# Attention rows of a macaron kernel put in the order k units, q units, next row's stack; row 0's preparation one block later in chunks 6 and 7; the last y transposed into another bank

## The chip, the core and the metric

One NeuronCore of a Trainium2 chip runs the whole program. The metric is the device time of one execution in microseconds, lower is better. The engines run their own instruction streams in program order and meet only at semaphores: TensorE (PE, with PEld for its weight loads), VectorE (DVE), ScalarE (ACT), GpSimd (POOL) and SyncE (SP, which issues the DMAs).

## What is computed

4096 tokens of 128 numbers pass through half a feed-forward block, a linear-attention block and half a feed-forward block again:

```python
x = x + 0.5 * ffn(layernorm(x))       # 16 experts, the best 4 by a grouped gate, and a shared one
x = x + attn(layernorm(x))
x = x + 0.5 * ffn(layernorm(x))

def attn(x):                          # x is 16 sequences of 256 tokens, 16 heads of 8
    q, k, v = heads(x @ w_qkv.T)
    q1 = exp(q @ rf.T / 8 - norm(q))  # 64 random features
    k1 = exp(k @ rf.T / 8 - norm(k))
    kv  = einsum('bhnf,bhnd->bhfd', k1, v)
    den = einsum('bhnf,bhf->bhn', q1, k1.sum(axis=2))
    out = einsum('bhnf,bhfd->bhnd', q1, kv) / (den + 1e-6)
    return merge(out) @ w_out.T + b_out
```

## The kernel before, in words

The program has three stages. `ffn(0, 0)` goes over 8 chunks of 512 tokens, each in 9 blocks of 128 hidden columns (`j` = 0 to 8). In a block TensorE makes the gate product of block `j + 1`, the up product of block `j` and the down product of block `j - 3`, each of three 512-column matmuls; ScalarE makes silu and the high part of the gated product, VectorE the gating and the routing of the next chunk, GpSimd the low part. Then `attention` goes over 16 rows of 256 tokens. Then `ffn(CHUNKS, LN_FFN2)` is the second feed-forward block. All data stay in SBUF.

The order on every engine is written out by hand, and each hand-over is a semaphore. The attention rows are pipelined: `row(a)` of each engine does the features of row `a`, finishes row `a - 1` and prepares rows `a + 1` and `a + 2`. TensorE's units in it, with short names used below:

- K0 to K3 (`k_unit`) and Q0 to Q3 (`q_unit`): the feature products of k and q into the two halves of the bank pair pG. A unit waits until ScalarE has taken the exponential of the unit two before it (`k_features`, `q_features`; eK0 to eQ3). K0 and K1 of a row are issued at the end of the row before. Each Q unit is two matmuls of 256 columns with two weight loads.
- KV0, KV1 (`kv_product`) and O (`o_product`, of row `a - 1`): matmuls with 32 weight columns, four side by side. O reads the q features of its row (exp_q, which is silu_g's memory) and kv_own, so it waits for eQ3 and for VectorE's `kv_mask` (KVM), and eQ0 of the next row waits for O.
- TO, TON, PROJ (`transpose_o`, `transpose_on`, `projection`): the end of row `a - 1`, through ScalarE's `o_copy` (OC), VectorE's `divide`, ScalarE's `on_copy` (ONC) and VectorE's `add_projection` (ADDP). `transpose_kv` (TKV) follows ScalarE's `kv_copy` (KVC).
- TX (`transpose_x`) of row `a + 2`, from VectorE's normalised xn into bank T2, which is the bank pY; QKV (`qkv_product`) of row `a + 2`, after ScalarE's `x_t_copy` (XT) and after the stack copies have emptied banks T0 and T1.
- TS2, TS3, TS0, TS1 (`transpose_stack`) of row `a + 1`: the stacked k (2 and 3) and q (0 and 1) parts, into T0 and T1. ScalarE copies 2 and 0 out (SC2, SC0), VectorE 3 and 1 (SC3, SC1). The stack holds the norms, which come by ScalarE's `qk_hi` (copy and square), VectorE's `squared_norms`, ScalarE's `norms` (a logarithm LN and an exponential NORM) and VectorE's `norm_parts` (NP).

In before TensorE's row is O, K2 and K3, TO, KV0, TS2 and TS3, Q0, TON, Q1, KV1, TX, Q2, PROJ, Q3, TS0 and TS1, TKV, K0 and K1 of the next row, QKV. ScalarE's is eK0, eK1, qk_hi twice, OC, LN, NORM, eK2, eK3, SC2, eQ0, ONC, eQ1, eQ2, KVC, XT, eQ3, SC0. `attention` loops over rows 2 to 11 and writes the others out.

What rows 0 and 1 need is made inside the first feed-forward block: statements `if at(f0, c, j, chunk, block)` put TX, QKV, the stack, the norms and their copies behind given blocks of chunks 6 (`CHUNKS - 2`) and 7. Row 0 also holds the last down product and the last `transpose_y`, which puts y into T2, after which `add_y` adds it to X. A wait on `ffn_x_done` stands between that and TX of row 2, since both use T2.

Of the kernel before, what the change touches and what calls it, by code (L numbers as in the profile page):

```python
# [86 lines left out]
def macaron_kernel(nc, x, wall, gate_k, gate_b, wqkv, wout, b_out, rft, pair_sel, norm_sel, out):  # L87
# [3 lines left out]
    with ExitStack() as ctx:  # L91
# [468 lines left out]
        def _(act):  # L560
# [65 lines left out]
            def ffn(f0, ln0):  # L626
                def chunk(c, prev, nxt, nxt2):
                    f = c + f0
                    n0, m0 = f * BLOCKS, f * PAIRS
                    for j in range(BLOCKS):  # L630
# [128 lines left out]
            def row(a, p):  # L759
# [24 lines left out]
                if has(a, 0):
                    q_features(a, 1)
                    q_features(a, 2)
                    kv_copy(a)
# [34 lines left out]
        def _(dve):  # L822
# [140 lines left out]
            def ffn(f0, ln0):  # L963
                def chunk(c, prev, nxt, nxt2):
# [184 lines left out]
            def row(a, p):  # L1149

                if has(a, 1):
# [15 lines left out]
                if first_row(a):  # L1167
                    add_y(CHUNKS - 1, CHUNKS - 1, T2)
                if has(a, 2):
                    ln_apply(a + (2 + LN_ATT), (a + 2) * BT, 2)  # L1170
                elif last(a + 1):
# [510 lines left out]
```

## Time and profile before

| what | value |
|---|---|
| median of 3 runs | 525.26 us (524.27 to 528.1) |
| the profiled execution, its own time | 527.23 us |
| span of that execution in the trace | 525.4 us, granted clock 0.992 of full |
| PE busy | 489.3 us (93% of the span) |
| PEld busy | 372.9 us (71%) |
| DVE busy | 397.5 us (76%) |
| ACT busy | 386.1 us (73%) |
| POOL busy | 282.7 us (54%) |
| attention rows, row 0's K2 to row 15's O | 196.85 to 341.29 us, with one more row behind |

The page counts a matmul as busy from its drawn start to a modelled end, so neighbouring matmuls overlap in the drawing, and a 93% busy PE is not a PE at its peak. A timeline row is a run of equal instructions: start, length, engine, line, operation, tiles, count, and in brackets the idle time before it with what ended it. The chain that ended last is 77% PE, 8% DVE, 5% issue, 5% ACT.

### The profile page before, as it was taken

The numbers are of one execution on the slowest core, as the hardware profiler recorded it, in microseconds if no ns is written. First come the engines' busy times: TensorE is split into PE (matmuls) and PEld (weight loads), VectorE is DVE, ScalarE is ACT, GpSimd is POOL, SyncE is SP. The second block draws the span as 40 slices with busy tenths as digits, with TensorE's granted clock in tenths as the row PEclk, the third lists the DMA queues.
The fourth block names the chain that finished last, engine by engine and source line by source line (L and its number), as shares of the span: only waits on it lengthen the run. The fifth ranks groups of instructions, "written<-read, shape, count | busy, mean of one in ns | idle before, by whom it ended". The sixth has DMA issues, their size and how long they took to land.

```text
span 525.4 us, 11666 instructions
## 1 busy us (share of the span) xinstructions
PE 489.3 (93%) x3152; PEld 372.9 (71%) x3152; DVE 397.5 (76%) x1195; ACT 386.1 (73%) x770; POOL 282.7 (54%) x316
## 2 busy tenths in 40 slices
PE   1799999999998998999999999987999999999995
PEld 0467778787776785776767767755778778778784
DVE  4587898988887765666667667777899898897854
ACT  4377877877854867888888888866787787876553
POOL 3576776676775552122122222645777676685563
PEclk9989999999998999999999999999999999999999
DMA  5086464273370700000000000007347256266261
GB/s 198 23 200 150 90 154 108 58 160 89 74 162 3 161 1 1 2 2 0 0 0 0 0 1 2 1 2 163 78 107 162 73 117 169 58 130 162 66 141 40
DMA packets 25600, 40.83 MB, mean 78 GB/s; under 512 B 3288, under 2 KB 8800, under 8 KB 25568
## 3 DMA queue, kind: packets, MB, share of 16 engines
q1 hardware_dynamic: 25136, 38.69, 31.4%
q10 hardware_dynamic: 432, 1.77, 0.9%
q8 instruction: 13, 0.21, 0.2%
q14 instruction: 19, 0.16, 0.1%
HBM read 37.83 MB, written 2.62 MB: 77 GB/s over the span
## 4 chain that ended last, share of the span: by engine, by line
PE 77%; DVE 8%; issue 5%; ACT 5%; POOL 2%; DMA 2%; POOLq 0%; SPq 0%; DVEq 0%; ACTq 0%
PE pG L1236 6%; PE pG L1237 5%; PE pG L1238 5%; PE pY L1236 5%; PE pY L1238 5%; PE pY L1237 5%; PE T L1450 5%; PE T L1435 4%; PE pU L1236 3%; PE pU L1237 3%; PE pU L1238 3%; PE pU L1501 3%; PE pU L1522 3%; PE pG L1487 3%; PE pC L1534 2%
## 5 line engine op out<-in xcount | busy, mean ns | idle before, releaser
L486 POOL TENSOR_TENSOR gated_lo<-gated,gated_hi 128x512 fp32r<-128x512 f32 x144 | 186.1, 1296 | 87.0 <-ACT gated_hi L568 86.7
L568 ACT ACTIVATE gated_hi<-gated 128x512 fp32r<-128x512 f32 x144 | 90.7, 630 | 66.7 <-DVE gated L986 65.9
L661 ACT ACTIVATE silu_g<-pG 128x512 f32<-128x512 f32 x128 | 75.6, 591 | 2.2 <-PE pG L1238 2.0
L980 DVE TENSOR_TENSOR pU<-pU,silu_g 128x512 f32<-128x512 f32 x80 | 55.9, 699 | 24.9 <-PE pU L1238 20.7
L1236 PE MATMUL pG<-x_hi,w_hi 128*128 (+1 forms) x144 | 65.9, 458 | 4.8 <-ACT silu_s L655 2.6
L986 DVE TENSOR_TENSOR gated<-pU,cw 128x512 f32<-128x512 f32 x80 | 55.3, 692 | 8.3 <-issue 3.3
L1236 PE MATMUL pY<-gated_hi,w_hi 128*128 128x512 f32 x144 | 57.0, 396 | 2.0 <-POOL gated_lo L486 2.0
L1237 PE MATMUL pG<-x_lo,w_hi 128*128 (+1 forms) x144 | 57.6, 400 | 0.0
L1238 PE MATMUL pG<-x_hi,w_lo 128*128 (+1 forms) x144 | 57.6, 400 | 0.0
L1238 PE MATMUL pY<-gated_hi,w_lo 128*128 128x512 f32 x144 | 56.4, 392 | 0.0
L1237 PE MATMUL pY<-gated_lo,w_hi 128*128 128x512 f32 x144 | 56.2, 390 | 0.0
L738 ACT ACTIVATE silu_g<-pG 128x512 f32<-128x512 f32 x64 | 38.5, 603 | 10.3 <-PE pG L1487 9.5
L531 POOL TENSOR_TENSOR X<-X,bout_rows 128x256 f32 (+1 forms) x16 | 11.7, 732 | 63.7 <-DVE X L1139 63.7
L1236 PEld LDWEIGHTS pG<-x_hi,w_hi 128*128 128x128 f32 x144 | 27.7, 192 | 17.5 <-issue 6.6
L1236 PE MATMUL pU<-x_hi,w_hi 128*128 (+1 forms) x96 | 38.4, 400 | 0.0
L1237 PE MATMUL pU<-x_lo,w_hi 128*128 (+1 forms) x96 | 38.1, 397 | 0.0
L1238 PE MATMUL pU<-x_hi,w_lo 128*128 (+1 forms) x96 | 37.9, 395 | 0.0
L980 DVE TENSOR_TENSOR pC<-pC,silu_g 128x512 f32<-128x512 f32 x48 | 33.4, 695 | 3.3 <-PE pC L1238 3.0
L731 ACT ACTIVATE exp_k<-pG 128x512 f32<-128x512 f32 x64 | 35.1, 609 | 0.0
L986 DVE TENSOR_TENSOR gated<-pC,cw 128x512 f32<-128x512 f32 x48 | 33.2, 692 | 1.6
L1236 PEld LDWEIGHTS pY<-gated_hi,w_hi 128*128 128x128 f32 x144 | 27.0, 188 | 9.6 <-POOL gated_lo L486 2.1
L524 POOL TENSOR_SCALAR stack<-stack 128x512 fp32r<-128x512 f32 x16 | 9.9, 622 | 41.4 <-ACT stack L568 40.7
(146 smaller groups left out, 1135.2 us busy)
## 6 DMA issues: line engine op xcount, KB each, us to landing
cw<-combine_rows SPq DMA_DIRECT2D x128, 256.0 KB, 5.6
X<-x_dram SPq DMA_DIRECT2D x8, 256.0 KB, 2.7
out_dram<-X SPq DMA_DIRECT2D x8, 256.0 KB, 2.1
exp_k<-wall_dram ACTq DMA_DIRECT2D x1, 576.0 KB, 4.6
silu_g<-wall_dram ACTq DMA_DIRECT2D x1, 576.0 KB, 6.1
gated<-wall_dram ACTq DMA_DIRECT2D x1, 576.0 KB, 7.9
combine_rows<-cwt SPq DMA_DIRECT2D x16, 32.0 KB, 1.8
wqkv_sb<-wqkv_dram SPq DMA_DIRECT2D x1, 192.0 KB, 6.8
```

Source lines behind the costliest of these rows:

```text
L486: nc.gpsimd.tensor_tensor(gated_lo[:, j % 3], gated[:, j % 3], gated_hi[:, j % 3].bitcast(F32), ALU.subtract).then_inc(gated_lo_done, 1)
L568: return nc.scalar.activation(o, i, ACT.Copy)
L661: nc.scalar.activation(silu_g[:, (j - 1) % 4], pG[:, j % 2], ACT.Silu).then_inc(silu_done, 1)
L731: nc.scalar.activation(exp_k[:, cols], pG[:, u % 2], ACT.Exp, scale=NF ** -0.5).then_inc(exp_done, 1)
L738: nc.scalar.activation(exp_q[:, u * CT:(u + 1) * CT], pG[:, u % 2], ACT.Exp, scale=NF ** -0.5).then_inc(exp_done, 1)
L980: tt(up, up, silu_g[:, (j - 1) % 4], ALU.mult).then_inc(s_used, 1)
L986: tt(gated[:, j % 3], up, factor, ALU.mult).then_inc(gated_done, 1)
L1236: nc.tensor.matmul(o, w_h, x_h, start=start, stop=False)
L1237: nc.tensor.matmul(o, w_h, x_l, start=False, stop=False)
L1238: return nc.tensor.matmul(o, w_l, x_h, start=False, stop=stop)
L1435: nc.tensor.matmul(qkv_bank(a, t)[:, 0:3 * H], x_t[:, t * P:(t + 1) * P], wqkv_sb[:], start=True, stop=True).then_inc(qkv_ready, 1)
L1450: last = nc.tensor.matmul(bank[0:STACK, i * BT + t * P:i * BT + (t + 1) * P], stack[:, 2 * QG * t + 2 * s + i, :], ident_r[:], start=True, ...
```

## The change

1. **Rows.** TensorE's row becomes K2 and K3, O, Q0, KV0, Q1, KV1, TO, Q2, TS2 and TS3, TX, Q3, TS0, TON, K0 of the next row, TS1, TKV, PROJ, K1 of the next row, QKV. ScalarE's and VectorE's rows follow: eK2 and eK3 come ahead of the norms, OC goes between LN and NORM, eQ0, eQ1 and KVC ahead of SC2, ONC and XT behind eQ3; VectorE's ADDP and KVM go to the end of the row.
2. **Q units** are one matmul of 512 columns over two groups of heads, in place of two of 256, with one weight load; `o_product` reads its columns from where they now lie.
3. **Chunks 6 and 7**: row 0's TX, QKV tiles and their copies stand one block later; the table change of ScalarE with LN and NORM moves from block 2 of chunk 7 to block 3; TS1 of row 0 goes behind K0 and K1. Row 2's normalisation moves from VectorE in row 0 to GpSimd in chunk 7.
4. **The last y** is transposed into pC in place of T2, and the wait for `ffn_x_done` goes from ahead of TX to ahead of row 0's TO.

```diff
@@ def q_unit(a, u) @@
-                for i in range(2):
-                    last = nc.tensor.matmul(pG[:, u % 2, i * BT:(i + 1) * BT], rf_r[:, i * P:(i + 1) * P],
-                                            qk_r[:, u, :], start=True, stop=True)
-                last.then_inc(feat_ready, 1)
+                groups, i = slice(2 * (u // 2), 2 * (u // 2) + 2), u % 2
+                nc.tensor.matmul(pG[:, u % 2], rf_r[:, i * P:(i + 1) * P],
+                                 qk_r[:, groups, :].rearrange("p g n -> p (g n)"), start=True,
+                                 stop=True).then_inc(feat_ready, 1)
@@ TensorE, chunk 6: one of the moved steps @@
-                        if at(f0, c, j, CHUNKS - 2, 6):
+                        if at(f0, c, j, CHUNKS - 2, 7):
                             pe.wait_ge(v_ready, 1)
                             qkv_tile(0, 1)
@@ VectorE, chunk 6 @@
-                        if at(f0, c, j, CHUNKS - 2, 5):
+                        if at(f0, c, j, CHUNKS - 2, 6):
                             qk_lo(0, 0)
                             v_copy(0, 0, 0)
@@ ScalarE, chunk 7 @@
-                        if at(f0, c, j, CHUNKS - 1, 2):
+                        if at(f0, c, j, CHUNKS - 1, 3):
                             nc.scalar.preload_act_table_set("natural_log_exp_and_others")
+                            norm_logs(0)
                             norms(0)
@@ GpSimd, chunk 7 @@
+                        if at(f0, c, j, CHUNKS - 1, 3):
+                            rstd_of(LN_ATT + 2, 2)
+                        if at(f0, c, j, CHUNKS - 1, 5):
+                            ln_apply(LN_ATT + 2, 2 * BT, 2)
@@ TensorE, row 0 @@
                 if first_row(a):
-                    transpose_y(CHUNKS - 1, T2)
-                    pe.wait_ge(ffn_x_done, CHUNKS)
+                    transpose_y(CHUNKS - 1, pC)
```

How the instructions stand. First TensorE in row 12, which is written out behind the loop (rows 2 to 11 read the same but for register instructions). Before, from K2 and K3 on (O stands ahead of them):

```order
L1478 MATMUL pG<-rf_r,qk_r 128x256 x4
L1534 MATMUL pC<-ident,o_sb 128x128 x4
L1501 MATMUL pU<-exp_k,v_ones 32x128 x8
L1450 MATMUL T<-ident_r,stack 104x128 x8
L1487 MATMUL pG<-qk_r,rf_r 128x256 x2
L1541 MATMUL pC<-ident,on 128x128 x2
L1487 MATMUL pG<-qk_r,rf_r 128x256 x2
L1501 MATMUL pU<-exp_k,v_ones 32x128 x8
L1244 MATMUL pY<-ident,xn 128x128 x2
L1487 MATMUL pG<-qk_r,rf_r 128x256 x2
L1547 MATMUL pC<-wout_sb,on_t 128x128 x2
L1487 MATMUL pG<-qk_r,rf_r 128x256 x2
```

The same stretch of the changed kernel, from K2 and K3 to TS0:

```order
L1475 MATMUL pG<-rf_r,qk_r 128x256 x4
L1520 MATMUL pU<-silu_g,kv_own 32x256 x8
L1484 MATMUL pG<-qk_r,rf_r 128x512
L1498 MATMUL pU<-exp_k,v_ones 32x128 x8
L1484 MATMUL pG<-qk_r,rf_r 128x512
L1498 MATMUL pU<-exp_k,v_ones 32x128 x8
L1534 MATMUL pC<-ident,o_sb 128x128 x4
L1484 MATMUL pG<-qk_r,rf_r 128x512
L1459 MATMUL T<-ident_r,stack 104x128 x8
L1252 MATMUL pY<-ident,xn 128x128 x2
L1484 MATMUL pG<-qk_r,rf_r 128x512
L1459 MATMUL T<-ident_r,stack 104x128 x4
```

O, Q0, KV0, Q1 and KV1 now stand between K3 and TO, and TS2 and TS3 stand four units later than they did.

Second, ScalarE in the same row. Before, from behind the second square of `qk_hi`:

```order
L568 ACTIVATE o_sb<-pU 128x512
L716 ACTIVATE ln_n<-n,norm_least 128x64
L718 ACTIVATE norm<-ln_n 128x64
L731 ACTIVATE exp_k<-pG 128x512 x2
L568 ACTIVATE qk_r<-T 104x512
L738 ACTIVATE silu_g<-pG 128x512
L568 ACTIVATE on_t<-pC 128x256
L738 ACTIVATE silu_g<-pG 128x512 x2
L568 ACTIVATE kv_t<-pU 128x256
L568 ACTIVATE x_t<-pY 128x256
L738 ACTIVATE silu_g<-pG 128x512
L568 ACTIVATE qk_r<-T 104x512
```

The changed kernel from the same place:

```order
L738 ACTIVATE exp_k<-pG 128x512 x2
L721 ACTIVATE ln_n<-n,norm_least 128x64
L572 ACTIVATE o_sb<-pU 128x512
L725 ACTIVATE norm<-ln_n 128x64
L745 ACTIVATE silu_g<-pG 128x512 x2
L572 ACTIVATE kv_t<-pU 128x256
L572 ACTIVATE qk_r<-T 104x512
L745 ACTIVATE silu_g<-pG 128x512 x2
L572 ACTIVATE on_t<-pC 128x256
L572 ACTIVATE x_t<-pY 128x256
L572 ACTIVATE qk_r<-T 104x512
```

The two exponentials of k stand first, SC2 (the first qk_r row) stands between the pairs of q exponentials, and ONC (on_t) and XT (x_t) behind both pairs.

Third, TensorE in row 0. Before, from KV0 to TKV:

```order
L1501 MATMUL pU<-exp_k,v_ones 32x128 x8
L1450 MATMUL T<-ident_r,stack 104x128 x8
L1487 MATMUL pG<-qk_r,rf_r 128x256 x4
L1501 MATMUL pU<-exp_k,v_ones 32x128 x8
L1276 MATMUL pY<-ident,y_sb 128x128 x4
L1244 MATMUL pY<-ident,xn 128x128 x2
L1487 MATMUL pG<-qk_r,rf_r 128x256 x4
L1450 MATMUL T<-ident_r,stack 104x128 x8
L1509 MATMUL pU<-ident,kv_t 128x128 x2
```

The changed kernel, from Q0 to Q3:

```order
L1484 MATMUL pG<-qk_r,rf_r 128x512
L1498 MATMUL pU<-exp_k,v_ones 32x128 x8
L1484 MATMUL pG<-qk_r,rf_r 128x512
L1498 MATMUL pU<-exp_k,v_ones 32x128 x8
L1484 MATMUL pG<-qk_r,rf_r 128x512
L1459 MATMUL T<-ident_r,stack 104x128 x8
L1284 MATMUL pC<-ident,y_sb 128x128 x4
L1252 MATMUL pY<-ident,xn 128x128 x2
L1484 MATMUL pG<-qk_r,rf_r 128x512
```

TS2 and TS3 (the row with stack) stand behind three Q units instead of ahead of all of them, and y goes to pC while x goes to pY.

## Rows read from the trace of the kernel before

**Rows 1.** Busy time by engine in three stretches, the granted clock after the engines
```profile
core 0: us, PE busy (x) PEld busy (x) DVE busy (x) ACT busy (x) POOL busy (x), PEclk, DMA share, GB/s
165.00:170.00 5.00, 4.25 (x11) 3.04 (x12) 2.11 (x6) 1.88 (x5) 1.37 (x2) 0.66 0.03 7
207.70:341.30 133.60, 132.08 (x1372) 96.34 (x1372) 90.21 (x301) 115.68 (x277) 36.76 (x63) 1.00 0.00 1
```

**Rows 2.** Waits of PEld in rows 1 to 14: us in total, times, longest
```profile
PEld pC L1534 <- ACT o_sb L568: 3.9, 14, 0.3
PEld T L1435 <- DVE qk_r L1116: 3.6, 13, 0.6
PEld pY L1244 <- DVE xn L847: 2.4, 10, 0.2
```

**Rows 3.** Timeline of TensorE in one row of the loop
```profile
246.25 1.07 PE L1522 MATMUL pU<-silu_g,kv_own 128*32 128x256 f32 x16
247.25 0.74 PE L1478 MATMUL pG<-rf_r,qk_r 104*128 104x256 f32 x4
248.04 0.66 PE L1534 MATMUL pC<-ident,o_sb 128*128 128x128 f32 x4
248.62 0.65 PE L1501 MATMUL pU<-exp_k,v_ones 128*32 128x128 f32 x16
249.20 0.95 PE L1450 MATMUL T<-ident_r,stack 128*104 128x128 f32 x8
...
251.44 0.44 PE L1244 MATMUL pY<-ident,xn 128*128 128x128 f32 x2
251.64 0.48 PE L1487 MATMUL pG<-qk_r,rf_r 104*128 104x256 f32 x2
...
252.64 0.87 PE L1450 MATMUL T<-ident_r,stack 128*104 128x128 f32 x8
253.34 0.41 PE L1509 MATMUL pU<-ident,kv_t 128*128 128x128 f32 x2
253.51 0.84 PE L1478 MATMUL pG<-rf_r,qk_r 104*128 104x256 f32 x4
254.33 1.56 PE L1435 MATMUL T<-wqkv_sb,x_t 128*128 128x384 f32 x4
```

**Rows 4.** Timeline of ScalarE in the same row: SC2, eQ2, SC0
```profile
249.82 0.60 ACT L568 ACTIVATE qk_r<-T 104x512 fp32r<-104x512 f32 x1 [0.33 <-PE T L1450]
...
252.16 0.60 ACT L738 ACTIVATE silu_g<-pG 128x512 f32<-128x512 f32 x1 [0.32 <-PE pG L1487]
...
253.66 0.62 ACT L568 ACTIVATE qk_r<-T 104x512 fp32r<-104x512 f32 x1
```

**Rows 5.** Timeline of TensorE in row 0: K2, TS2, TX, then O
```profile
196.85 0.64 PE L1478 MATMUL pG<-rf_r,qk_r 104*128 104x256 f32 x4
...
199.29 0.92 PE L1450 MATMUL T<-ident_r,stack 128*104 128x128 f32 x8 [0.52 <-DVE stack L1112]
...
203.28 0.41 PE L1244 MATMUL pY<-ident,xn 128*128 128x128 f32 x2 [1.39 <-DVE xn L847]
...
207.69 1.07 PE L1522 MATMUL pU<-silu_g,kv_own 128*32 128x256 f32 x16
```

**Rows 6.** Timeline at the end of the rows: O in row 15, O behind it
```profile
341.29 1.07 PE L1522 MATMUL pU<-silu_g,kv_own 128*32 128x256 f32 x16
...
351.20 1.07 PE L1522 MATMUL pU<-silu_g,kv_own 128*32 128x256 f32 x16 [0.86 <-DVE kv_own L1146]
```

**Rows 7.** Timeline in chunk 6, then the wait in chunk 7
```profile
163.84 1.37 DVE L954 SCALAR_TENSOR_TENSOR combine<-kept,w_sum 128x64 f32<-128x64 f32 x1
165.08 0.41 DVE L1088 TENSOR_TENSOR stack<-T,stack 128x256 fp32r<-128x256 f32 x1
165.41 0.28 DVE L1094 COPY v_ones<-T 128x128 f32<-128x128 f32 x1
...
165.75 1.58 PE L1435 MATMUL T<-wqkv_sb,x_t 128*128 128x384 f32 x2 [2.46 <-DVE v_ones L1094]
...
181.51 0.50 PE L1236 MATMUL pG<-x_hi,w_hi 128*128 128x512 f32 x1 [0.56 <-ACT silu_g L661]
```

More of the change, by code:

```diff
@@ L536, in row @@
                     stack_dup(a + 1)
-                if has(a, 2):
+                if has(a, 2) and not first_row(a):
                     rstd_of(a + (2 + LN_ATT), 2)
@@ L778, in row @@
                 if has(a, 1):
+                    norm_logs(a + 1)
+                if has(a, -1):
+                    o_copy(a - 1)
+                if has(a, 1):
+                    norms(a + 1)
+                if has(a, 0):
+                    q_features(a, 0)
+                    q_features(a, 1)
+                    kv_copy(a)
+                if has(a, 1):
                     stack_copy(a + 1, 2)
                 if has(a, 0):
-                    q_features(a, 0)
+                    q_features(a, 2)
+                    q_features(a, 3)
                 if has(a, -1):
                     on_copy(a - 1)
[L784 to L787, printed above, removed]
                 if has(a, 2):
                     x_t_copy(a + 2)
-                if has(a, 0):
-                    q_features(a, 3)
                 if has(a, 1):
@@ L1157, in row @@
                     norm_parts(a + 1)
+                if has(a, 2) and not first_row(a):
+                    ln_apply(a + (2 + LN_ATT), (a + 2) * BT, 2)
+                elif last(a + 1):
+                    dve.wait_ge(att_x_done, 4)
+                    ln_stats(LN_FFN2 + 1, CT, TILES)
                 if last(a):
@@ L1167, in row @@
                 if first_row(a):
[L1168 to L1171, printed above, removed]
-                    dve.wait_ge(att_x_done, 4)
-                    ln_stats(LN_FFN2 + 1, CT, TILES)
-                if has(a, -1):
-                    add_projection(a - 1)
+                    add_y(CHUNKS - 1, CHUNKS - 1, pC)
+                if has(a, 3):
+                    att_stats(a + 3)
+                elif a == ROWS - 3:
+                    dve.wait_ge(att_x_done, 2)
+                    ln_stats(LN_FFN2, 0, TILES)
                 if last(a + 1):
@@ L1528, in transpose_o @@
                 pe.wait_ge(o_copied, a + 1)
-                if not isinstance(a, int) or a > 0:
+                if first_row(a):
+                    pe.wait_ge(ffn_x_done, CHUNKS)
+                else:
                     pe.wait_ge(att_x_added, a)
@@ L1572, in row @@
                     pe.wait_ge(gated_done, CHUNKS * BLOCKS + Q_CREDIT)
+                if has(a, -1):
+                    o_product(a - 1)
                 if has(a, 0):
+                    pe.wait_ge(qk_even_ready, 2 * a + 2)
+                    q_unit(a, 0)
                     kv_product(a, 0, p)
```

107 lines of the change are left out of this document (46 added, 61 removed).

## The prediction

> **What bounds the kernel now.** I read the page first (PE 93% busy, the chain 77% PE), then the windows by stage. Rows 1 to 14 of the attention take 133.6 us, with PE busy for 132.1 of them and ACT for 115.7 [rows 1]. From the O of row 1 at 207.69 to the O of row 15 at 341.29 there are 14 rows, so one row is 9.54 us [rows 5, 6]. The busy share hides idle pieces, since ends are modelled, so the third view is the timeline of one row [rows 3] and the fourth the waits of the weight loads [rows 2].
>
> TensorE's own time in a row comes from runs without a wait. From 251.64 to 253.51 stand Q2, PROJ, Q3, TS0, TS1 and TKV, 18 matmuls of 128 or 256 columns, in 1.87 us [rows 3]. TS0 and TS1 with 8 matmuls take 253.34 - 252.64 = 0.70 us there, about 0.09 each. QKV, drawn as 1.56 us with a fill of about 0.27, is 4 x 0.32 = 1.29. The other units I estimate from the same rows: O 0.86 and each KV 0.44 (drawn 1.07 and 0.65, less the fill of the last matmul), TO 0.44, PROJ 0.44, a pair TS2 and TS3 or TS0 and TS1 0.74, TX, TON and TKV 0.22 each, a K or Q unit 0.24. Check: 0.24 + 0.44 + 0.24 + 0.74 + 0.22 = 1.88 against 1.87. The row: 0.86 + 0.88 + 0.44 + 0.44 + 1.47 + 0.66 + 8 x 0.24 + 1.29 = 8.0 us.
>
> So nearly 1.6 us of a row is no work. About half of it are the six changes between units with 32 and with 128 weight columns: from O at 246.25 to K2 at 247.25 is 1.00 us for 0.86 of work, and K2's weight load (about 0.11) is not hidden either, so leaving O costs 0.22; from KV0 to TS2 is 0.58 for 0.44 [rows 3]. I take 0.1 to enter and 0.2 to leave, together 0.9. The rest, about 0.7, are four waits: TO for OC (PEld waited 14 times in 14 rows, 3.9 us), TX for xn (10 times, 2.4 us), QKV for the stack copies (13 times, 3.6 us for VectorE's alone) [rows 2], and K1 for eQ2. What PEld waits partly lies under the matmul before it. On PE itself I put them at 0.3, 0.1, 0.2 and 0.1, because every one also exposes a weight load.
>
> **The change, rows 1 to 14.** No wait of the row is needed by the arithmetic; they come from the order. I laid the new order out from K2 = 0 with the lengths above. From PE's last matmul to ScalarE's start I take 0.2 (Q2 drawn at 251.64 ends at about 251.96, eQ2 starts at 252.16 [rows 3, 4]) and 0.05 back. A full bank on ScalarE takes 0.6 us to its end and 0.49 to the next one, a half bank 0.38 and 0.27. PE: K2, K3 to 0.47, O 0.57 to 1.45, Q0 1.67, KV0 2.0, Q1 2.67, KV1 to 3.45, TO 3.67, Q2 4.10, TS2 4.33, TS3 4.70, TX 5.07, Q3 5.29, TS0 5.52, TON 5.89, K0 6.11, TS1 6.34, TKV 6.71, PROJ 6.93, K1 7.37, QKV 7.61 to 8.90. ScalarE: qk_hi ends its issue at 0.75 (QKV of the row before ends at 0), eK2 0.75, eK3 1.23, LN 1.71, OC 1.93, NORM 2.42, eQ0 2.58, eQ1 3.10, KVC 3.65, SC2 4.90, eQ2 5.39, eQ3 5.88, ONC 6.37, XT 6.64, SC0 6.90.
>
> Each hand-over against its need: OC is done at 2.53 and TO wants it at 3.6, where before it was late; NP at 3.2, TS2 at 4.3; xn at 3.7, TX at 5.1; VectorE's divide at 5.4, TON at 5.9; SC3 at 6.0, TS1 at 6.3; SC1 at 7.6, the second half of QKV at 8.25; ONC at 6.75, PROJ at 6.9; KVM at 8.4, O of the next row at 9.5. Three are tight: SC2 ends at 5.50 with TS0 at 5.52 (a weight load exposed, 0.12), eQ2 5.99 with K0 6.11, SC0 7.52 with QKV 7.61. One Q unit of 512 columns in place of two of 256 takes 0.23 for 0.24: 0.04 us a row. The layout has six changes of width, as many as before, and ends at 8.90. With 0.12 for TS0 and 0.03 for the other two a row is 9.05. Gain 14 x 0.49 = 6.9 us. Bounds: 8.9 without any wait (9.0 gained), 9.54 if every wait only moves (nothing).
>
> A page bears on the weight loads. 18 matmuls with 18 loads in 1.87 us are 0.104 us each [rows 3], which leaves no room for a load apart from its matmul. The Trainium skill (TensorE: Matmul & The Clock Gate, "Part 3: Packing small matmuls") says that a weight load overlaps running matmuls only where the row group differs; by that rule each dropped load would be worth its full time. By the row the merge is worth 0.04 us a row, by the rule about 0.44. The sum goes by the row.
>
> **Row 0.** From K2 at 196.85 to O at 207.69 are 10.84 us, with a wait of 0.52 at TS2 for the norms and of 1.39 at TX, which comes behind the last y, `add_y` and VectorE's xn [rows 5]; each exposes a load besides. In the new order TS2 stands behind Q0, KV0, Q1, KV1 and Q2, and y and x no longer share a bank, with xn ready since chunk 7. Laid out from K2 = 0 (last down 0.48 to 1.17, eK2 done 1.05, Q0 1.17, KV0 1.5, Q1 2.15, KV1 2.5, Q2 waits for eQ0 until 3.1, TS2 3.4, y 4.2, TX 4.6, Q3 4.85, TS0 5.05, K0 5.4, TS1 5.65, TKV 6.0, K1 6.25, QKV 6.8 behind SC0) the row is 8.1. Gain 2.7; at the low end only the two idle pieces less Q2's new wait, 1.4.
>
> **The last row.** O of row 15 at 341.29 to the O behind it at 351.20 are 9.91 us, with 0.86 of wait for KVM [rows 6]. In the new order O, Q0 and KV0 cover VectorE's sigmoid of the logits, but KVM now stands behind ADDP, and that behind PROJ and ONC, the last copy of ScalarE's row. K2 to the last O comes to 8.6 (ONC 6.4, PROJ to 7.4, the first gate product to 8.1 beside ADDP and KVM). Gain 1.3; low end 0, if KVM comes 1.3 later.
>
> **Chunks 6 and 7.** In block 6 of chunk 6 PE stood 2.46 us until VectorE had done combine, the stack's low part and the v copy [rows 7]; `transpose_combine` behind it needs combine anyway. One block later the two last (0.33 + 0.28) are out of that wait, and the second QKV tile finds its copy ready at block 7: gain 0.5. Row 2's xn, moved to GpSimd, lies between its low parts, which TensorE needs only three blocks later. In chunk 7 ScalarE swaps tables twice; PE waited 0.56 us for silu there [rows 7]. Now the copy of y goes ahead of silu 3 and both swaps between silu 3 and 4; I get 0.85 of wait in place of 0.7 with its load, and 0.25 back for TS1, no longer waited for in block 8. Taken at 0, bounds -1.1 and +0.3. After the 2.46 us pause the granted clock was 0.66 of full over 165 to 170, that is at its lower level (1.2 GHz) for part of it [rows 1], which cost about 1.7 us. The new pause is near 2.0 us; whether the clock falls after it I can't tell from one instance. The sum assumes it does, and 1.7 more is the upper bound.
>
> **Sum.** 6.9 + 2.7 + 1.3 + 0.5 = 11.4 us. The profiled execution took 527.23 with a span of 525.4, so span 514.0 and 515.8 for its own time; the median before was 525.26, 2 us below that execution, so 513.9.
>
> **Rivals.** (a) *The waits only move in part.* ScalarE has 7.8 us of issue in a 9 us row, and SC2 now stands ahead of eQ2 and eQ3 and waits for TS2, which waits in PE's order for Q2 and so for eQ0. If each tight hand-over exposes a load and some wait, a row is 9.35: 2.7 + 2.0 + 1.0 + 0.5 = 6.2, so 519. For it speaks that ScalarE idled 0.33 before SC2 and 0.32 before eQ2 already [rows 4]; against it the slack of over 0.5 us at five other places. (b) *No gain in the loop.* Rows stay at 9.54, only row 0 and the pause gain: 3 to 4 us, 521.8. (c) *Slower.* The loop eQ0, Q2, TS2, SC2, eQ2, eQ3, ONC, XT, SC0, QKV, qk_hi, eK2, eK3, LN, OC, NORM, eQ0 becomes the bound. By my lengths it is 8.2 us (0.6 + 0.4 + 0.6 + 1.5 + 0.5 + 0.8 + 1.3 + 0.75 + 1.75). It decides from 9.54, so its 8 crossings would each have to cost 0.16 us more. At 10.1 it gives 14 x 0.56 = 7.8 more, less 3.2 elsewhere: 530. ScalarE's idle time in rows 1 to 14, 133.6 - 115.7 = 17.9 us [rows 1], speaks against it. (d) *Loads are not hidden.* If dropping a load is worth 0.11, 64 Q units give 7 us more, less the 0.6 counted: 507.5. The row of 18 loads speaks against it. It is the page's rule above.
>
> **Chances.** Forecast (rows 8.9 to 9.2) 0.70; (a) 0.14; (b) 0.08; (c) 0.04; (d) 0.04. About 1% (5.3 us) is what a measurement of this kernel can tell from no change. Faster by over 1% (under 520.0): the forecast, (d) and most of (a), 0.87; same 0.09; slower 0.04. Range: best case 9.0 + 2.9 + 1.4 + 0.5 + 1.7 = 15.5, 509.7; the other end is the far side of (a), 519.5.
>
> **What would show it.** In the timeline of the new kernel: row period 9.05 (O to O), TO, TX and QKV without a wait, ScalarE idle before SC2 and not before OC; row 0 from K2 to K2 8.1; block 6 of chunk 6 released by combine; no wait at TX in row 0. It is wrong if TS0, K0 or QKV wait over 0.2 us each, if ScalarE is never idle in a row, or if PE waits for KVM at each O.

## The result, and the profile after

| | before | changed |
|---|---|---|
| median of 5 runs | 524.86 us (524.1 to 528.1) | 517.03 us (516.13 to 519.17) |
| ratio, 95% interval | | 0.9843 (0.9816 to 0.987) |
| the profiled execution, its span | 527.23, 525.4 us | 519.17, 517.4 us |

Faster by 7.8 us (6.8 to 9.7 by the interval); 11.4 were forecast. The first view of the changed kernel is busy time by windows, over the stretches of [rows 1] (the second from the O of row 0 to the O behind row 14):

```profile
165.00:170.00 5.00, 3.86 (x10) 3.12 (x11) 3.51 (x7) 1.44 (x4) 2.15 (x2) 0.53 0.03 7
207.20:334.70 127.50, 125.69 (x1327) 92.49 (x1330) 92.57 (x302) 112.55 (x277) 37.15 (x63) 1.00 0.00 1
```

The rows shrank from 133.6 to 127.5 us, and the clock after chunk 6's pause is lower than before (0.53, 0.66 before). TensorE's timeline of one loop row answers to [rows 3]:

```profile
252.10 1.07 PE L1520 MATMUL pU<-silu_g,kv_own 128*32 128x256 f32 x16
253.10 0.50 PE L1484 MATMUL pG<-qk_r,rf_r 104*128 104x512 f32 x1
...
255.10 0.66 PE L1534 MATMUL pC<-ident,o_sb 128*128 128x128 f32 x4
255.52 0.48 PE L1484 MATMUL pG<-qk_r,rf_r 104*128 104x512 f32 x1
255.84 0.87 PE L1459 MATMUL T<-ident_r,stack 128*104 128x128 f32 x8
256.54 0.41 PE L1252 MATMUL pY<-ident,xn 128*128 128x128 f32 x2
...
257.45 0.41 PE L1541 MATMUL pC<-ident,on 128*128 128x128 f32 x2
...
259.20 1.45 PE L1444 MATMUL T<-wqkv_sb,x_t 128*128 128x384 f32 x4
...
261.05 1.07 PE L1520 MATMUL pU<-silu_g,kv_own 128*32 128x256 f32 x16
```

O to O is 8.95 us, and no unit has a wait. Some weight loads still wait, for a time that lies mostly under the matmul before them. Over the same rows the waits of PEld have these two (us in total, times, longest), where [rows 2] had 3.9, 3.6 and 2.4 us at TO, QKV and TX:

```profile
PEld pG L1484 <- ACT exp_k L738: 4.2, 10, 0.5
PEld T L1459 <- ACT qk_r L572: 2.0, 13, 0.2
```

ScalarE's timeline of the same row shows where the idle time is ([rows 4] before):

```profile
256.38 0.60 ACT L572 ACTIVATE qk_r<-T 104x512 fp32r<-104x512 f32 x1 [0.75 <-PE T L1459]
256.87 1.08 ACT L745 ACTIVATE silu_g<-pG 128x512 f32<-128x512 f32 x2
```

Idle ahead of SC2, as laid out, and not ahead of eQ2. Row 0 and the end of the rows in TensorE's timeline ([rows 5, 6] before): K2 of rows 0, 1 and 14, then the places that wait.

```profile
198.30 0.63 PE L1475 MATMUL pG<-rf_r,qk_r 104*128 104x256 f32 x4
...
203.06 0.38 PE L1252 MATMUL pY<-ident,xn 128*128 128x128 f32 x2
...
206.28 0.93 PE L1475 MATMUL pG<-rf_r,qk_r 104*128 104x256 f32 x4
...
323.01 0.94 PE L1475 MATMUL pG<-rf_r,qk_r 104*128 104x256 f32 x4
...
331.00 0.44 PE L1541 MATMUL pC<-ident,on 128*128 128x128 f32 x2 [1.21 <-DVE on L1139]
...
332.62 0.82 PE L1475 MATMUL pG<-rf_r,qk_r 104*128 104x256 f32 x4
333.79 0.51 PE L1475 MATMUL pG<-rf_r,qk_r 104*128 104x256 f32 x2 [0.35 <-ACT exp_k L738]
...
340.47 0.71 PE L1547 MATMUL pC<-wout_sb,on_t 128*128 128x128 f32 x4 [0.26 <-ACT on_t L572]
...
343.08 1.07 PE L1520 MATMUL pU<-silu_g,kv_own 128*32 128x256 f32 x16 [1.21 <-DVE kv_own L1154]
```

The group drawn at 332.62 is K1 and K2 of row 15, since no QKV stands between them there; K2 itself starts at 332.97. VectorE's timeline at those two waits names what is late:

```profile
328.55 0.87 DVE L842 BATCH_NORM_STATS2 stats<-X 128x6 f32<-128x128 f32 x4 [1.92 <-POOL xn L478]
...
330.45 0.49 DVE L1139 TENSOR_TENSOR on<-pC,rden 128x128 f32<-128x128 f32 x2
...
341.75 0.41 DVE L928 MAX8 top<-masked 128x8 f32<-128x16 f32 x4 [0.16 <-DVE masked L918]
...
342.28 0.42 DVE L1147 TENSOR_TENSOR X<-pC,X 128x256 f32<-128x256 f32 x1
342.61 0.42 DVE L1154 TENSOR_TENSOR kv_own<-pU,head_mask 128x256 f32<-128x256 f32 x1
```

In row 14 the statistics of FFN2's second chunk took the place that a normalisation has in the other rows, ahead of the division. They wait for GpSimd's xn, and the division and TON behind them wait too. In row 15, ADDP and KVM stand behind the four routing steps that `route(CHUNKS, 4, 8)` makes. KVM stood behind these before the change too; what is new is that ADDP stands behind them as well, ahead of KVM, and that they start later, since the division ahead of them waits for TO. Last chunks 6 and 7 ([rows 7] before), TensorE, then VectorE and GpSimd:

```profile
142.72 0.27 PE L1271 MATMUL T<-ident,combine 128*128 128x128 f32 x1
...
166.14 0.45 PE L1271 MATMUL T<-ident,combine 128*128 128x128 f32 x1 [3.22 <-DVE combine L962]
...
186.24 0.50 PE L1244 MATMUL pG<-x_hi,w_hi 128*128 128x512 f32 x1 [0.83 <-ACT silu_g L665]
```

```profile
164.63 1.37 DVE L962 SCALAR_TENSOR_TENSOR combine<-kept,w_sum 128x64 f32<-128x64 f32 x1
```

```profile
164.60 1.26 POOL L486 TENSOR_TENSOR gated_lo<-gated,gated_hi 128x512 fp32r<-128x512 f32 x1 [0.88 <-ACT gated_hi L572]
```

The pause is 3.22 us, not 2.0, though it now ends with combine. TensorE's first line above, at 142.72, is the transpose of the combine weights in chunk 5, a station to count from. In the kernel before it is

```profile
141.88 0.27 PE L1263 MATMUL T<-ident,combine 128*128 128x128 f32 x1
```

From it to the end of the pause are 165.75 - 141.88 = 23.87 us before and 166.14 - 142.72 = 23.42 after. So the pause ends 0.45 us earlier, near the 0.5 of the forecast; it is longer because TensorE comes to it 1.2 us earlier (163.29 - 141.88 = 21.41 before, 162.92 - 142.72 = 20.20 after).

**Where the 8.0 us between the spans lie**, K2(n) being K2 of row n and O(n) the O of row n's values, which TensorE issues in the row behind (the prediction names it by the row in which it stands: its O of row 15 is O(14)). A row goes from O to O before the change (row 0 from its K2) and from K2 to K2 after it (row 15 to its O). From TensorE's first matmul (10.85 us before, 11.38 after) to K2(0): 186.00 before, 186.92 after, a loss of 0.92. Row 0: 10.84 to 7.98, gain 2.86. Rows 1 to 14: 133.60 to 332.97 - 206.28 = 126.69, gain 6.91. Row 15: 9.91 to 343.08 - 332.97 = 10.11, loss 0.20. The first matmul came 0.53 later (over all traces it starts between 10.44 and 11.52 us), and the rest is within 0.1.

The 6.91 of rows 1 to 14 is made of two unlike parts. In the kernel before, O(13) is

```profile
333.10 1.07 PE L1522 MATMUL pU<-silu_g,kv_own 128*32 128x256 f32 x16
```

so rows 1 to 13 took 333.10 - 207.69 = 125.41 us and row 14, which has no QKV, 8.19. After, rows 1 to 13 take 323.01 - 206.28 = 116.73, a gain of 8.68, and row 14 takes 332.97 - 323.01 = 9.96, a loss of 1.77.

### The profile page after: what moved, and what is told of

It reads as the page before. It is cut to its first block, busy times and chain, and to the rows that moved or that the text cites. A ratio compares the mean times of both kernels' runs of the same rounds, so it can differ in the third digit from the quotient of the medians.

```text
span 517.4 us, 11534 instructions
## 1 busy us (share of the span) xinstructions
PE 482.6 (93%) x3088; PEld 369.0 (71%) x3088; DVE 397.2 (77%) x1193; ACT 382.6 (74%) x770; POOL 283.5 (55%) x318
## 3 DMA queue, kind: packets, MB, share of 16 engines
q10 hardware_dynamic: 432, 1.77, 0.9%
## 4 chain that ended last, share of the span: by engine, by line
PE 76%; DVE 8%; issue 6%; ACT 4%; POOL 3%; DMA 2%; POOLq 0%; SPq 0%; DVEq 0%; ACTq 0%
PE pG L1244 6%; PE pY L1244 5%; PE pG L1246 5%; PE pG L1245 5%; PE pY L1246 5%; PE pY L1245 5%; PE T L1459 4%; PE T L1444 4%; PE pG L1484 4%; PE pU L1244 3%; PE pU L1246 3%; PE pU L1245 3%; PE pU L1498 3%; PE pU L1520 3%; PE pG L1475 3%
## 5 line engine op out<-in xcount | busy, mean ns | idle before, releaser
L665 ACT ACTIVATE silu_g<-pG 128x512 f32<-128x512 f32 x128 | 75.6, 590 | 2.3 <-PE pG L1246 2.0
L745 ACT ACTIVATE silu_g<-pG 128x512 f32<-128x512 f32 x64 | 35.9, 606 | 1.3 <-PE pG L1484 1.2
L1246 PEld LDWEIGHTS pG<-x_hi,w_lo 128*128 128x128 f32 x144 | 27.7, 193 | 6.3
```

The costliest lines, as they stand in the source:

```text
L665: nc.scalar.activation(silu_g[:, (j - 1) % 4], pG[:, j % 2], ACT.Silu).then_inc(silu_done, 1)
L745: nc.scalar.activation(exp_q[:, u * CT:(u + 1) * CT], pG[:, u % 2], ACT.Exp, scale=NF ** -0.5).then_inc(exp_done, 1)
L1246: return nc.tensor.matmul(o, w_l, x_h, start=False, stop=stop)
```

## The experiments

The kernels were measured in several sets, and medians drifted between them (the kernel before: 524.86, 526.48, 526.63 and 527.88 us), so kernels of different sets are compared by their ratio to it, or by stations in their traces. All are built on the changed kernel unless said otherwise.

**The last rows.** VectorE's order:

```diff
-                elif last(a + 1):
-                    dve.wait_ge(att_x_done, 4)
-                    ln_stats(LN_FFN2 + 1, CT, TILES)
...
                 if first_row(a):
                     add_y(CHUNKS - 1, CHUNKS - 1, pC)
+                if last(a + 1):
+                    dve.wait_ge(att_x_done, 4)
+                    ln_stats(LN_FFN2 + 1, CT, TILES)
...
                 if last(a):
+                    kv_mask(a)
                     route(CHUNKS, 4, 8)
...
-                if has(a, 0):
+                if has(a, 0) and not last(a):
                     kv_mask(a)
```

> The changed kernel with two places of VectorE's order mended: in row 14 the statistics of FFN2's second chunk stand behind the division and stack copy again, as before the change, and in row 15 KVM stands ahead of the routing steps 4 to 8. Theory: both places, and not the loop, took back the part of the forecast that the last two rows missed. In the changed kernel K2(14) to K2(15) is 9.61 us and K2(15) to O(15) 10.46; expected 7.7 to 8.4 and 9.2 to 9.5, O(15) about 2.2 us earlier, the whole 514.8 us. Rival: the wait moves on in row 14 to POOL's xn or ScalarE's copies, which stand in the same places as before: row 14 stays over 9.2, and the whole gains less than 1.2 us. Second rival: the routing of chunk 8 ends late, and what O(15) gains is lost at the first blocks of FFN2 (last O to end above 174.3).

515.12 us, ratio 0.9782 (0.9756 to 0.9808). TensorE's timeline:

```profile
327.63 0.41 PE L1542 MATMUL pC<-ident,on 128*128 128x128 f32 x2
...
331.18 0.42 PE L1260 MATMUL T<-xt_sb,gk 128*32 128x128 f32 x8 [0.44 <-DVE x_hi L1207]
...
338.58 1.07 PE L1521 MATMUL pU<-silu_g,kv_own 128*32 128x256 f32 x16
```

The wait at TON is gone, and O(15) no longer waits for KVM. The expectation took K1 at 332.62 for K2(15). From K2 itself, at 332.97, the changed kernel has 9.96 us for row 14 and 10.11 for row 15; here they are 8.57 and 9.00: 2.5 us together. By the expectation's own stations they are 8.06 and 9.51. From the last O to the end it is 174.7 us, 174.3 in the changed kernel; but its second profile and those of the other kernels with the new order and without this mending have 174.3 to 174.8, so no loss behind the rows is shown. The first theory holds. Row 14 is still 0.4 us longer than before the change (8.19).

**What sets a row.** Three kernels. Each Q unit as two matmuls again, with O's columns to match (left out here):

```diff
-                nc.tensor.matmul(pG[:, u % 2], rf_r[:, i * P:(i + 1) * P],
-                                 qk_r[:, groups, :].rearrange("p g n -> p (g n)"), start=True,
-                                 stop=True).then_inc(feat_ready, 1)
+                for i in range(2):
+                    last = nc.tensor.matmul(pG[:, u % 2, i * BT:(i + 1) * BT], rf_r[:, i * P:(i + 1) * P],
+                                            qk_r[:, u, :], start=True, stop=True)
```

> The changed kernel with each Q unit as two matmuls of 256 columns again instead of one of 512 (and O's columns to match). By the rows of the kernel before (the forecast's 0.04 us a row) nothing of note: 0.6 us slower in all, rows of 9.0 us. By the rule of the Trainium skill, TensorE: Matmul & The Clock Gate, Part 3: Packing small matmuls, as worked out in the forecast (0.44 us a row): rows of 9.4 us and the whole 524 us. Rival by position: in the new order ScalarE and not TensorE sets the length, so the split costs nothing at all and the rows stay 8.96.

518.58 us, ratio 0.984 (0.9814 to 0.9865). From TensorE's timeline:

```profile
251.85 1.07 PE L1519 MATMUL pU<-silu_g,kv_own 128*32 128x256 f32 x16
252.85 0.50 PE L1484 MATMUL pG<-qk_r,rf_r 104*128 104x256 f32 x2
...
260.81 1.07 PE L1519 MATMUL pU<-silu_g,kv_own 128*32 128x256 f32 x16
```

A row is 8.96 to 8.97 us. The merge is worth 0.01 us a row, and the 0.44 that the forecast had worked out by the rule is refuted for this kernel. Next the projection issued twice, on top of the mended last rows:

```diff
                 pe.wait_ge(on_copied, a + 1)
+                for t in range(2):
+                    nc.tensor.matmul(pC[:, BT + t * P:BT + (t + 1) * P], on_t[:, t * P:(t + 1) * P], wout_sb[:],
+                                     start=True, stop=True)
```

> The changed kernel with the last rows mended, and with each row's projection issued twice into the same bank: 4 more matmuls a row, at 0.112 us from start to start 0.45 us of TensorE's work. Theory (the forecast's: in the new order no wait of TensorE is left in a row, so TensorE's own work sets its length): rows of 8.95 + 0.45 = 9.40 us, 12 rows of it and more than 6 us of the whole. Rival: ScalarE, which is idle for only 0.9 us a row, or the chain over several engines sets the length: rows stay at 8.95 to 9.1.

```profile
252.81 1.07 PE L1521 MATMUL pU<-silu_g,kv_own 128*32 128x256 f32 x16
...
262.21 1.07 PE L1521 MATMUL pU<-silu_g,kv_own 128*32 128x256 f32 x16
```

A row is 9.40 us, the whole 521.29 (ratio 0.9889). And two more copies on ScalarE, again on top of the mended last rows:

```diff
+                for i in range(2):
+                    copy(spare[:, i * BT:(i + 1) * BT], pU[:, 0, 0:BT])
                 copy(kv_t[:], pU[:, 0, 0:BT]).then_inc(kv_copied, 1)
```

> The changed kernel with the last rows mended, and with two more copies of 256 columns by ScalarE into an unused buffer ahead of the copy of kv_t, some 0.28 us each from start to start, 0.56 us a row. Theory: ScalarE has 0.75 us of idle time right behind that place (ahead of the copy of stack 2), so rows stay 8.95 us within 0.1. Rival (the forecast's mechanism of a loss, a loop over ScalarE that sets the row): rows of 9.4 to 9.5 us.

```profile
253.83 0.66 ACT L573 ACTIVATE spare<-pU 128x256 f32<-128x256 f32 x2
...
254.96 0.60 ACT L573 ACTIVATE qk_r<-T 104x512 fp32r<-104x512 f32 x1 [0.20 <-PE T L1463]
```

The rows stay at 8.96 us (241.72 to 250.68 and so on): the idle 0.75 shrank to 0.20. The whole is 514.81 us, ratio 0.976 (0.9731 to 0.9789), 6.5 us less than with the projection issued twice, and 14 times 0.45 is 6.3. So in the new order TensorE's own work, with what its changes of width cost, is the length of a row, and ScalarE's is not.

**VectorE's share in the reordering.** Its old row, all else new (the same with ScalarE's old row was not tried). The lines that these replace are left out:

```diff
                 if first_row(a):
                     add_y(CHUNKS - 1, CHUNKS - 1, pC)
+                if has(a, 2) and not first_row(a):
+                    ln_apply(a + (2 + LN_ATT), (a + 2) * BT, 2)
...
+                if has(a, -1):
+                    add_projection(a - 1)
...
+                if has(a, 3):
+                    att_stats(a + 3)
...
                 if has(a, 0):
                     kv_mask(a)
...
+                if has(a, 1):
+                    stack_copy(a + 1, 1)
```

> The changed kernel with VectorE's old order within a row (add_projection and the statistics ahead of the stack copy 1, the normalisation behind the division), all other engines in the new order. Theory: TensorE now transposes K2 and Q stack 1 (TS1) in the middle of the row, and the projection comes after them; an ADDP that waits for the projection ahead of stack copy 1 holds back K3 and Q2, so a row grows by 0.4 to 1.0 us over 8.96 while row 14, with its statistics behind the division again, shrinks by 1.0. Rival: VectorE has so much idle time that its order is of no weight, rows of 8.96 to 9.05 us.

560.28 us, ratio 1.0623: 32 us slower than the kernel before in the same set. TensorE and then VectorE:

```profile
254.04 0.91 PE L1444 MATMUL T<-wqkv_sb,x_t 128*128 128x384 f32 x2 [1.44 <-DVE qk_r L1124]
...
261.33 0.44 PE L1252 MATMUL pY<-ident,xn 128*128 128x128 f32 x2 [1.36 <-DVE xn L855]
```

```profile
251.86 0.42 DVE L1147 TENSOR_TENSOR X<-pC,X 128x256 f32 x1 [2.72 <-PE pC L1547]
...
253.31 0.68 DVE L1124 CAST qk_r<-T 104x512 fp32r<-104x512 f32 x1
```

A row is 12.14 us. VectorE stands 2.72 us at ADDP for a projection that TensorE now makes near the row's end; KVM and stack copy 1 stand behind it, and QKV waits for the bank. The other wait is TX for an xn that comes behind the division and the stack copy. The sign was right and the size, 3.2 us a row, over three times what I had expected. The wait is at QKV, and not at K3 and Q2 as I had thought, and row 14 did not shrink by 1.0 us: from O to O it is 10.29 us, 10.74 in the changed kernel.

**Row 0 alone**, on the kernel before: last y in pC, the wait moved to TO, row 2's normalisation on GpSimd.

```diff
-                    transpose_y(CHUNKS - 1, T2)
-                    pe.wait_ge(ffn_x_done, CHUNKS)
+                    transpose_y(CHUNKS - 1, pC)
```

> The kernel before with only this of the change: the last y into pC instead of T2, with the wait for ffn_x_done at TO instead of TX, and POOL's normalisation of row 2 in chunk 7 instead of VectorE's in row 0. The order of the rows, the Q units and the preparation in chunks 6 and 7 stay. Theory of the forecast: the 0.52 us wait at TS2 stays, the 1.39 us at TX goes; the order of a row adds the rest. Expected K2(0) to O(0) 9.3 to 9.6 us where the kernel before has 10.84, rows as before (9.57 and 9.65), the whole 1.3 us less than before. Rival: the wait at TX is only displaced, to TO in row 1 or to ScalarE's copies, and O(0) to O(1) grows by what row 0 gains: no change of the whole within 0.5 us.

523.43 us, ratio 0.9945 (0.9925 to 0.9965). TensorE:

```profile
195.38 0.64 PE L1482 MATMUL pG<-rf_r,qk_r 104*128 104x256 f32 x4
...
197.79 0.92 PE L1454 MATMUL T<-ident_r,stack 128*104 128x128 f32 x8 [0.49 <-DVE stack L1116]
...
200.22 0.38 PE L1248 MATMUL pY<-ident,xn 128*128 128x128 f32 x2
...
204.60 1.07 PE L1526 MATMUL pU<-silu_g,kv_own 128*32 128x256 f32 x16
```

K2(0) to O(0) is 9.22 us (10.84 before). The rows behind it keep their length, so the 1.39 us wait was no displaced one: together the three edits are worth 1.6 of row 0's 2.86, and the order the other 1.2. The ratio says 2.9 us (1.8 to 3.9) for the whole, more than the 1.6 that the trace shows in row 0; what the rest is stays open.

**Chunk 6.** Six kernels, the changed one again among them. The preparation back in its old blocks:

```diff
-                        if at(f0, c, j, CHUNKS - 2, 7):
+                        if at(f0, c, j, CHUNKS - 2, 6):
                             pe.wait_ge(v_ready, 1)
                             qkv_tile(0, 1)
```

> The changed kernel with row 0's preparation back in the blocks of the kernel before (chunk 6 blocks 1, 3, 6 and chunk 7 block 0 on TensorE, the steps on the other engines likewise). Theory: the shift by a block is what brought TensorE early to the combine's transpose and cost 1 us there, a half clock of 6.8 us instead of 3.4: undone, K2(0) comes 0.5 to 1.5 us earlier, and the whole is 515.5 to 516.5 us, the half clock 3.4 us. Rival (the forecast's own: the shift gains 0.5 us): 517.5 us. Second rival: the length of the half clock varies by itself and the shift changes nothing measurable: 517.0 within 0.3 us.

517.21 us, ratio 0.9823 (0.9798 to 0.9849), where the split Q units of the same set had 0.984: nothing that the interval can tell from zero. The transpose of the combine weights a block later:

```diff
                         if at(f0, c, j, CHUNKS - 2, 7):
+                            pe.wait_ge(ffn_x_done, f)
+                            transpose_combine(f + 1)
+                        if at(f0, c, j, CHUNKS - 2, 8):
                             pe.wait_ge(v_ready, 1)
...
-                        if j == 6 and nxt:
+                        if j == 6 and nxt and not at(f0, c, j, CHUNKS - 2, 6):
```

> The changed kernel with one edit in chunk 6 alone: the transpose of the combine weights stands behind block 7's products instead of block 6's, and QKV tile 1 one block later, in block 8. Theory: the 3.22 us pause at the combine is what takes the clock down to half for 6.8 us; with nine more products ahead of it, the pause is about 1.0 us, the clock stays up, and chunk 6 ends 2 to 4.5 us earlier: the whole 513 to 515 us. Rival: the pause isn't lost time, since VectorE's gating work behind the combine (DVE stands for 1.37 us in it) is what TensorE waits for in the end: the time moves to a wait for gated values or for a DMA of the weights, and the whole stays within 1 us of 517.0. Second rival: the clock falls anyway, for another reason than the pause: then the gain is at most 2 us and the granted clock near 165 to 172 us reads as before.

516.97 us, ratio 0.9814 (0.9791 to 0.9837), and not the 513 to 515 of the theory. Most of the pause moved, to a wait of another kind:

```profile
165.90 0.30 PE L1271 MATMUL T<-ident,combine 128*128 128x128 f32 x1 [1.10 <-DVE combine L962]
...
168.36 0.47 PE L1244 MATMUL pG<-x_hi,w_hi 128*128 128x512 f32 x1 [1.46 <-ACT silu_g L665]
```

silu stands behind ScalarE's high part, that behind VectorE's gating, that behind combine. 3.22 us became 2.56, so the first rival has most of it. The pause filled with work:

```diff
+                            if at(f0, c, j, CHUNKS - 2, 6):
+                                pe.wait_ge(silu_done, n0 + (7 + SILU_CREDIT))
+                                for _ in range(12):
+                                    nc.tensor.matmul(pG[:, 0], w_block(w_hi, 0, block_of(8)), x_hi[:, cols],
+                                                     start=True, stop=True)
                             transpose_combine(f + 1)
```

> The changed kernel with 12 matmuls of 512 columns put into the pause ahead of the transpose of the combine weights in block 6 of chunk 6 (they wait for what ScalarE has already read, write into the gate bank that block 8 overwrites, and nobody reads them). They take 12 times 0.227 = 2.7 us of a pause of 3.22. Theory: an idle TensorE brings the clock down there; kept busy, it keeps 2.4 GHz, the windows from 163 to 174 us read 1.0, and K2(0) comes 2.5 to 3.4 us earlier though work was added: the whole 514 to 515.5 us. Rival: the clock falls for another reason (the load of the transfers, the time in the program): the windows read 0.66 as before and the whole is within 0.5 us of the changed kernel or slower by what stands past the pause.

```profile
164.38 3.04 PE L1410 MATMUL pG<-x_hi,w_hi 128*128 128x512 f32 x12 [1.58 <-DVE X L969]
167.26 0.27 PE L1271 MATMUL T<-ident,combine 128*128 128x128 f32 x1
```

517.32 us, ratio 0.9827 (0.9809 to 0.9845). The fill began late, because it stood behind the wait for `ffn_x_done`, and ended 1.35 us after combine (164.50 + 1.41). The clock stayed up, but the whole did not come to 514 to 515.5 us. One profile is no proof of what kept the clock up, as the next kernels show. The changed kernel once more, and both mendings together:

> The changed kernel itself once more, beside the other kernels of its call and on their chip, as their yardstick. Expected: rows of 8.96 us, K2(14) to K2(15) 9.6, K2(15) to O(15) 10.5, ratio to the kernel before 0.984 to 0.987. If the fall of the clock at block 6 of chunk 6 takes one piece or two or none by chance, K2(0) is between 184.5 and 187.0 us after TensorE's first transpose and the runs spread by 3 us; if two pieces belong to this order of work, it is 186.7 to 187.0 again.

> The changed kernel with both mendings: the order of VectorE in rows 14 and 15 (statistics of FFN2's second chunk behind the division; KVM ahead of routing steps 4 to 8) and the transpose of the combine weights one block later in chunk 6, with QKV tile 1 in block 8. Theory: the two are apart in the program and add up: 2.5 us from the last rows, 3.1 us at K2(0) (183.8 us after the first transpose where the changed kernel has 186.9), so 511.5 us, or 5 to 6 under the changed kernel on the same chip. Rival: the clock falls somewhere else once no pause is left at chunk 6 (with the later transpose alone it read 0.80 and 0.63 in row 14, near its 1.2 us wait): then the gain is 2.5 to 4 us.

518.06 us, ratio 0.9835 (0.9816 to 0.9855), and 515.25 us, ratio 0.9784 (0.9764 to 0.9804). Both together are no better than the last rows alone (0.9782), where 511.5 us was expected. The table has the granted clock of each profiled execution over 163 to 175 us and over 325 to 333 us (row 14). 0.86 is about 3.4 us at the lower level, 0.72 about 6.8. K2(0) is counted from the first matmul, and from the station in chunk 5:

| kernel | wait in chunk 6, us | clock there | K2(0) | K2(0) from chunk 5 | clock, row 14 |
|---|---|---|---|---|---|
| before | 2.46 | 0.86 | 186.00 | 54.97 | 1.00 |
| row 0 alone | 2.44 | 1.00 | 184.42 | 53.34 | 1.00 |
| old blocks | 2.40 | 1.00 | 184.60 | 53.03 | 1.00 |
| old blocks, last rows mended | 2.45 | 1.00 | 183.45 | 53.07 | 1.00 |
| changed | 3.22 | 0.72 | 186.92 | 55.58 | 1.00 |
| changed, again | 3.17 | 0.86 | 185.27 | 54.33 | 0.79 |
| last rows mended | 3.21 | 0.72 | 185.91 | 55.63 | 1.00 |
| Q units split | 3.21 | 0.72 | 186.68 | 55.62 | 1.00 |
| projection twice | 3.18 | 0.86 | 185.67 | 54.23 | 1.00 |
| ScalarE copies | 3.18 | 0.86 | 185.59 | 54.38 | 1.00 |
| VectorE's old order | 3.18 | 0.86 | 186.25 | 54.43 | (row 14 lies elsewhere) |
| combine later | 1.10 and 1.46 | 1.00 | 183.76 | 52.49 | 0.79 |
| both mended | 1.12 and 1.46 | 0.72 | 185.81 | 55.37 | 1.00 |
| filled | 1.58 | 1.00 | 185.17 | 54.06 | 0.79 |

Two rows of it as the windows have them, the combine later, alone and with the last rows mended:

```profile
163.00:175.00 12.00, 9.44 (x41) 7.03 (x40) 9.15 (x17) 6.47 (x13) 6.86 (x6) 1.00 0.46 109
```

```profile
163.00:175.00 12.00, 9.42 (x28) 6.61 (x27) 7.18 (x13) 5.29 (x11) 5.04 (x4) 0.72 0.52 115
```

The same waits end with the clock at either level. Behind the pause of 3.2 us the clock fell in all seven profiles that have it, for 3.4 us in four and 6.8 in three; behind the 2.4 us of the old placing it fell in one of four. That is a hint that the placing, or the longer pause that comes with it, brings the fall, and with so few profiles no more. A first 3.4 us at half clock costs 1.6 to 1.9 us (54.97 against 53.03 to 53.34), a second 1.2 to 1.4 (55.6 against 54.2 to 54.4). Last, the old blocks with the last rows mended:

> The changed kernel with the last rows mended and row 0's preparation back in the blocks of the kernel before: is the shift by a block worth having? By the stations at full clock the shift gains 0.9 us (first transpose to K2(0): 184.3 to 184.6 us in the old placing less what half clock costs, 183.5 in the new). Against that the new placing fell to half clock at the combine for two pieces of 3.41 us in four of its profiles and one in a fifth, the old for one, none and none. If the fall goes with the placing, the old placing is ahead by 1 to 2 us on the whole (513.5 us, ratio to the kernel before near 0.976); if it comes by chance alone, it is behind by 0.9 (516 us, ratio 0.980).

513.88 us, ratio 0.9759 (0.9732 to 0.9787), the lowest median, and what was expected if the fall goes with the placing. But the mended kernel with the idle ScalarE copies, of the same set, has the new placing, 514.81 us and the same ratio of 0.976, so the times do not decide it. Its own six runs show the price of the clock: the four with a mean clock of 0.993 to 0.995 took 512.9 to 514.1 us, the two with 0.984 and 0.985 took 515.6 and 516.3.

## Why the prediction was right in sign and 3 us off

- **Rows 1 to 14**, forecast 6.9, measured 6.91: the mechanism held, and the match of the number is luck. There is no wait at TO, TX, TON or QKV, and ScalarE is idle ahead of SC2. But rows 1 to 13 gained 8.68 us where 13 times 0.49 is 6.4, for two reasons. The 9.54 us of a row before was a mean that took in the short row 14 (8.19); without it the mean is 9.65. And the repeated row after is 8.95 to 8.98 where I had 9.05, since the three tight hand-overs cost nearly nothing. Row 14 lost 1.77 us where I had 0.49 gained. I had priced it like the others and had not followed VectorE's `elif last(a + 1)`, which moved with its `if`. Mended it is 8.57.
- **The merged Q units**, forecast 0.04 a row, measured 0.01. Rival (d), and with it the rule of the Trainium skill (TensorE: Matmul & The Clock Gate, "Part 3: Packing small matmuls") as I had applied it, gave 507.5; nothing of it is seen.
- **Row 0**, forecast 8.1 from K2 to K2, measured 7.98, gain 2.86 for 2.7.
- **The last row**, forecast 8.6, measured 10.11: this step failed, 1.5 us. I saw that KVM would stand behind ADDP and priced that at 0 to 1.3, but not that ADDP would come behind the four routing steps, nor that these would start later behind a later TO. With KVM ahead of them the row is 9.00. In it TensorE still waits 0.29 us at TON and 0.25 at PROJ, as in the changed kernel (0.29 and 0.26), and the layout had neither.
- **Chunk 6**, forecast 0.5 gained, measured 0.92 lost up to K2(0), in the profiled execution. The release by combine came 0.45 earlier, as forecast. The term that failed is the clock, which I had as "falls as before": it fell for 6.8 us in place of 3.4, and the second 3.4 cost about 1.3 us. Another 0.3 lies ahead of chunk 6 (131.03 us from the first matmul to the station before, 131.34 after), where nothing was changed. In its second profile, with 3.4 us at half clock as before, the same kernel comes to K2(0) at 185.27, which is 0.73 gained. What I also missed is that TensorE arrives earlier when the QKV tile and the wait ahead of it are gone, so the pause grew to 3.22 us where I had 2.0. Counted from chunk 5, and less 1.3 to 1.9 for the 3.4 us at half clock, the new placing comes to 52.3 to 53.1 us, an estimate from the table; the old one has 53.0 to 53.3 at full clock. So at full clock the shift by a block gains 1.0 us at most and perhaps nothing. Over all runs the mean clock of the new order was 0.9889 (15 executions of it and of the split Q units, none above 0.992), with the old blocks in the new order 0.9911 (11 executions), of the kernel before 0.9926 (28 executions in three sets, 15 at 0.996 or more). With the clock counted in, the shift brought nothing that the runs can tell from zero.
- **Chunk 7**, forecast 0.85 of wait, measured 0.83.
- **Rivals.** (b) is out. (a) is out as a mechanism, since no unit of TensorE in the loop waits, though the time came near its 519. (c) needed rows over 9.54; with VectorE's old order it is real, over VectorE and not ScalarE.

Sum: 11.4 - 1.5 (last row) - 1.4 (chunk 6) + 0.2 (rows 0 to 14) - 0.5 (later first matmul) - 0.1 = 8.1 us, against 8.0 between the spans. That the terms add up is no proof of each: rows 1 to 13 hide row 14, and chunk 6's term and the first matmul change from one execution to the next.

## What to carry to other kernels

When a loop row is reordered, write out the first and last rows as instructions too and price each by itself: the loop gave more than was laid out, and 2.5 us were lost in two special rows whose code moved along with a neighbour. An order is one thing over all engines: TensorE's and ScalarE's new order with VectorE's old one is 32 us slower than the old kernel. When a forecast goes by the mean of many rows, look whether a row of another length is in the mean. To learn what sets a row, add a known piece of work to each candidate: 0.45 us on TensorE came back in full, 0.55 us on ScalarE not at all.

## What the hardware showed that was not expected

- The clock after a wait of 1 to 2.5 us differs from one execution to the next: the same kernel ran from 512.9 to 516.3 us, and the same waits (1.10 and 1.46 us) left it at 1.00 and at 0.72. Behind the 3.2 us pause it fell each time, but for 3.4 or for 6.8 us. Even the 1.21 us at TON in row 14 was followed by half clock in three of six profiles with it. A gain under some 2 us cannot be read from one execution.
- combine on 64 columns takes 0.27 us in the median of its 16 instances, and 1.37 in chunk 6, before and after. There it starts 0.03 us behind GpSimd's gated_lo and ends 0.14 us behind it. The last instance in the second feed-forward block, 0.02 us behind a gated_lo at 484.61, takes 1.38; the other 14 lie beside no GpSimd instruction and take 0.27 to 0.28. By the Trainium skill (SBUF — State Buffer, "SBUF: two separate sides") VectorE and GpSimd share a port pair as an "exclusive lock", which the one that starts first holds for its whole instruction. The rows agree. By the difference, 1.37 - 0.27, it makes 1.1 us of the pause, an estimate. Starting combine ahead of gated_lo was not tried.
